# Second adjacency ahead of the first scores, a stack filled from two queues with fewer transfers, one value projection moved: a graph-attention block on one core

## The chip, the core and the metric

The kernel runs on one core of a Trainium2 chip. Its engines are TensorE (PE for matmuls, PEld for the weight loads that go with them), VectorE (DVE), ScalarE (ACT), GpSimd (POOL) and SyncE (SP), which here only issues DMAs. The metric is the device time of one execution in microseconds (us). A row that names SPq or ACTq shows that engine's sequencer issuing a DMA.

## The reference: what is computed

32 graphs of 256 nodes with 384 features, 6 heads of 64 features, and a boolean 256 x 256 adjacency for each graph. For each graph:

```
q, k, v = x @ Wq + bq, x @ Wk + bk, x @ Wv + bv        # split into 6 heads
probs   = softmax(q @ k.T / 8 + where(adj, 0, -9e15))
y       = x + (probs @ v, heads joined) @ Wf + bf
out     = layernorm(y)                                   # over the 384 features
```

All in float32. The kernel gets float32 precision by splitting operands into a high and a low part and adding three products (high by high, high by low, low by high).

## The kernel before, in words

Two graphs are one *pair*, 512 tokens; there are 16 pairs, and `turn(i)` is written for each engine as a list of its instructions in order. The engines meet only through semaphores, so the order within an engine is as written.

A turn has six units `u = 0..5`: feature chunk `c = u // 2` (128 features, two heads) and graph `u % 2`. In one unit TensorE does `scores(i, u)`, takes pieces of projection work from a table, transposes the probabilities of the unit before (`turn_probs`), and after units 1, 3 and 5 multiplies two units' probabilities by v (`times_v`). The table `WORK` lists the pieces in three places of each unit: ahead of `turn_probs`, behind it, and behind `times_v`. A piece `("q", 1, 0, 0)` is kind, how many pairs ahead, number, PSUM bank. Kind x is four 128 x 128 transposes of the input (three such pieces make a pair's x transposed), q and k are nine 512-column matmuls for one feature chunk, v and o nine 384-column matmuls for one token tile. `WORK_FIRST` and `WORK_SECOND` replace the table for pairs 0 and 1, while the pipeline fills; `FIRST` lists what is made before the first scores. A bank is written again only when its last content has been taken (`emptied`).

ScalarE takes a piece first (x and qk: the high part; v: a copy), VectorE then writes the low part. ScalarE also does the exponentials (`exps`), whose four tiles in a unit stand around the pieces of the first place, then the copy of transposed probabilities (`copy_turned`), then the pieces of the second place, then those of the third. GpSimd scales the probabilities (`scale_probs`) and, behind the units 0 and 1 of a turn, builds the next pair's mask from its adjacency (`build_mask`); a mask that waits for its adjacency holds the scaling of the next unit.

The scores need one operand of 128 rows for a head of 64 features. So each head's q and k, high and low, are copied from `qk_flat` into `qk_stack` by DMA (`stack_heads(j, c)`, SP's queue): one half of the partitions gets the rows 0, 1, 2 of `qk_flat` as they stand (one transfer, 64 partitions of 6,144 bytes, 384 KB), the other half rows 3, 2, 1 (three transfers of 64 x 2,048 bytes, 128 KB each). Two heads make a stack: 8 transfers, 1,536 KB, all of a head read from its own 64 partitions. `scores(i, u)` waits for the whole stack (`stacked[c]`) when `u` is even.

SP issues, in order: the inputs and weights, the first adjacency, the bias, the stack (0, 0) [pair, chunk], pair 1's x, the stack (0, 1), Wf, and then for turn 0 the stack (0, 2), pair 2's x, the adjacency of pair 1 (`load_adj`), and pair 1's stacks.

Of the kernel before, what the change touches and what calls it, by code (L numbers as in the profile page):

```python
# [49 lines left out]
def wait(eng, sem, value):  # L50

    if value > 0:
        eng.wait_ge(sem, value)


def graph_attention(nc, x, adj, wq, bq, wk, bk, wv, bv, wf, bf, out):
# [3 lines left out]
    C = D // P  # L60
# [27 lines left out]
    ]  # L88

    WORK_FIRST = [  # L90
# [6 lines left out]
    ]  # L97
    WORK_SECOND = [
# [6 lines left out]
    ]  # L105
    WORK_BEFORE_LAST = WORK[:3] + [
        ([("v", 1, 1, 0)], [], []),
# [10 lines left out]
    ]  # L118

    FIRST = [("x", 0, 5), ("x", 1, 6), ("x", 2, 7), ("q", 0, 0), ("k", 0, 1), ("q", 1, 2), ("k", 1, 0), ("v", 0, 1)]  # L120
    FIRST_X = FIRST[:C]

    LAST_BANKS = (0, 5, 6, 7)
# [4 lines left out]
    def work(i, u, at):  # L128

        special = {0: WORK_FIRST, 1: WORK_SECOND, PAIRS - 2: WORK_BEFORE_LAST, PAIRS - 1: WORK_LAST}  # L130
        for kind, ahead, n, bank in special.get(i.n, WORK)[u][at]:
# [4 lines left out]
    def turns(turn):  # L136

        for n in range(PAIRS):
            turn(Pair(n))

    with ExitStack() as ctx:
# [6 lines left out]
        def sem(name):  # L148
            return ctx.enter_context(nc.semaphore(name))
# [69 lines left out]
        qk_ready = sem("qk_ready")  # L219
        stacked = [sem(f"stacked{n}") for n in range(C)]  # L220
# [30 lines left out]

        halves = [slice(h * HD, (h + 1) * HD) for h in range(2)]

        STACK_DMAS = 8
        flat_words, stack_words = qk_flat[:].bitcast(F32), qk_stack[:].bitcast(F32)

        def stack_count(j):

            return j.count(16 * STACK_DMAS, 16 * STACK_DMAS)

# [10 lines left out]
        def flat_slot(j, n):  # L271

            return (j.par + n) % 2
# [6 lines left out]
        @block.sync  # L280
        def _(sp):
            def load_x(j):

                wait(sp, x_turned, j.plus(-2).count(C, C))
                sp.dma_start(x_raw[:, j.par], x_rows[j.n]).then_inc(x_loaded[j.par], 16)

            def load_adj(j):

                wait(sp, mask_built, j.plus(-2).count(2, 2))
                sp.dma_start(adj_raw[:, j.par], adj_rows[j.n]).then_inc(adj_loaded[j.par], 16)  # L290

            def load_resid(j):

                wait(sp, y_ready, j.plus(-1).count(T, T))
                sp.dma_start(resid[:], x_rows[j.n]).then_inc(resid_loaded, 16)

            def stack_heads(j, c):


                wait(sp, qk_ready, j.count(2 * C, 2 * c + 2))  # L300
                wait(sp, scores_done, j.plus(-1).count(2 * UNITS, 2 * (2 * c + 2)))
                slot = flat_slot(j, c)
                for h in range(2):
                    d, other = halves[h], halves[1 - h]
                    sp.dma_start(stack_words[d, c, h], flat_words[d, slot, 0:3]).then_inc(stacked[c], 16)  # L305
                    sp.dma_start(stack_words[other, c, h, 0], flat_words[d, slot, 3]).then_inc(stacked[c], 16)  # L306
                    sp.dma_start(stack_words[other, c, h, 1], flat_words[d, slot, 2]).then_inc(stacked[c], 16)  # L307
                    sp.dma_start(stack_words[other, c, h, 2], flat_words[d, slot, 1]).then_inc(stacked[c], 16)

            def store(j):  # L310

                wait(sp, normed, j.count(T, T))
                sp.dma_start(out_rows[j.n], y_sb[:, j.par]).then_inc(out_stored[j.par], 16)

            def turn(i):
                if i.n == 0:
                    stack_heads(i, 2)
                if i.n + 2 < PAIRS:
                    load_x(i.plus(2))
                if i.n + 1 < PAIRS:  # L320
                    load_adj(i.plus(1))
                    stack_heads(i.plus(1), 0)
                    if i.n >= 1:
                        load_resid(i.plus(-1))
                    stack_heads(i.plus(1), 1)
                if i.n >= 2:
                    store(i.plus(-2))
                if i.n + 1 < PAIRS:
                    stack_heads(i.plus(1), 2)

            for n in range(2):
                half = slice(n * QT, (n + 1) * QT)
                sp.dma_start(x_raw[:, 0, half], x_rows[0][:, half]).then_inc(first_x_loaded[n], 16)
            sp.dma_start(w_raw[WK], weights[WK]).then_inc(w_loaded[WK], 16)
            sp.dma_start(w_raw[WV], weights[WV]).then_inc(w_loaded[WV], 16)
            load_adj(Pair(0))
            sp.dma_start(bf_row[:], bf.partition_broadcast(P)).then_inc(bias_loaded, 16)
            stack_heads(Pair(0), 0)
            load_x(Pair(1))
            stack_heads(Pair(0), 1)  # L340

            sp.wait_ge(w_ready[WK], 1)
            sp.dma_start(w_raw[WF], weights[WF]).then_inc(w_loaded[WF], 16)

            sp.wait_ge(w_ready[WV], 1)
            turns(turn)
            last = Pair(PAIRS - 1)
            store(last.plus(-1))
            for t in range(T):

                sp.wait_ge(normed, last.count(T, t + 1))
                sp.dma_start(out_rows[PAIRS - 1][:, t], y_sb[:, last.par, t]).then_inc(last_stored, 16)
            for par in range(2):
                sp.wait_ge(out_stored[par], 16 * (PAIRS // 2 - par))
            sp.wait_ge(last_stored, 16 * T)
# [78 lines left out]
        def _(act):  # L434
# [34 lines left out]
            def take(kind, j, n, bank):  # L469
                if kind == "x":  # L470
                    act.wait_ge(x_turned, j.count(C, n + 1))
                    nc.scalar.copy(xt_high[:, n], proj_bank[bank][:]).then_inc(xt_high_ready, 1)  # L472
                elif kind in "qk":
                    act.wait_ge(qk_done, j.count(2 * C, 2 * n + "qk".index(kind) + 1))
                    if kind == "q":

                        if n < 2:
                            wait(act, stacked[n + 1], stack_count(j.plus(-1)))
                        else:
                            act.wait_ge(stacked[0], stack_count(j))  # L480
                    part, column = (0, bq_col) if kind == "q" else (2, bk_col)
                    nc.scalar.activation(qk_flat[:, flat_slot(j, n), part], proj_bank[bank][:], ACT.Identity,  # L482
                                         bias=column[:, n:n + 1]).then_inc(qk_high_ready, 1)
                elif kind == "v":
                    act.wait_ge(v_done, j.count(T, n + 1))
                    nc.scalar.copy(v_sb[:, j.par, n], proj_bank[bank][:, 0:D]).then_inc(v_ready, 1)
# [41 lines left out]
            split_weight(WK)  # L528
            split_weight(WV)
            act.wait_ge(bias_cols_ready, 1)  # L530
            for kind, n, bank in FIRST[C:]:
                take(kind, Pair(0), n, bank)
            turns(turn)
            copy_turned(Pair(PAIRS - 1), UNITS - 1)
# [4 lines left out]
        def _(dve):  # L539
# [122 lines left out]
            dve.wait_ge(bias_cols_ready, 1)  # L662
            for kind, n, bank in FIRST[C:]:
                take(kind, Pair(0), n, bank)
# [14 lines left out]
        def _(pe):  # L679
# [102 lines left out]
            def make_next(pieces):  # L782
                for kind, j, n, bank in pieces:

                    if bank in held:
                        pe.wait_ge(*emptied(*held[bank]))
                    if (kind, j.n, n) == ("v", 0, 0):
                        pe.wait_ge(w_ready[WV], 1)
                    make(kind, j, n, bank)
                    held[bank] = (kind, j, n)  # L790
# [25 lines left out]
            for t in range(T):  # L816
# [9 lines left out]
                bias_turned, 1)  # L826
            make_next((kind, Pair(0), n, bank) for kind, n, bank in FIRST[C:])
            turns(turn)
# [63 lines left out]
```

## Time and profile before

| | us |
|---|---|
| median of 3 runs (731.5 to 732.19) | 732.16 |
| the profiled execution | 732.88 |
| its span, first to last instruction | 731.1 |
| TensorE busy | 707.3 (97%) |
| ScalarE busy | 444.7 (61%) |
| VectorE busy | 391.1 (53%) |
| GpSimd busy | 291.6 (40%) |

The span is 1.78 us shorter than the execution's own time. Busy shares are means over the whole span; the granted TensorE clock is 1.00 when full (2.4 GHz) and 0.50 at its lower level (1.2 GHz). DMA share is the mean busy share of the 16 DMA engines and can pass 1 where packets overlap.

### The profile page before, as it was taken

How to read it: one execution, taken by the hardware profiler on the slowest of the kernel's cores; microseconds unless marked ns; L12 is line 12 of the kernel's file. 1: busy time of each engine (PE TensorE's matmuls, PEld its weight loads, DVE VectorE, ACT ScalarE, POOL GpSimd, SP SyncE). 2: the span in 40 equal slices, each digit the busy share in tenths (PEclk: the TensorE clock that was granted, in tenths of full speed). 3: DMA queues.
4: the chain of work that ended last, by engine and by line, in shares of the span. 5: the costliest groups of instructions: out<-in, count | busy, mean ns of one | idle time of the engine just before them, and what ended most of it. 6: DMA issues, size and time to landing. Idle time of an engine off the chain costs nothing.

```text
span 731.1 us, 13305 instructions
## 1 busy us (share of the span) xinstructions
PE 707.3 (97%) x4533; PEld 613.4 (84%) x4533; DVE 391.1 (53%) x1318; ACT 444.7 (61%) x1221; POOL 291.6 (40%) x522
## 2 busy tenths in 40 slices
PE   8659999999999999999999999999999999999995
PEld 7648788888898888888888888888889888888884
DVE  4225444645564655456555554665556465546576
ACT  4346766575665656566666565757566565656662
POOL 2122333343434434334352534334343443434662
PEclk9889999999999999999999999999999999999998
DMA  6967696577577766766677487757757766666502
GB/s 184 225 134 168 144 208 146 132 169 183 131 191 171 169 177 147 185 153 180 153 176 191 116 191 177 187 131 170 185 129 191 172 165 179 146 142 154 130 30 100
DMA packets 65349, 117.20 MB, mean 160 GB/s; under 512 B 15481, under 2 KB 40706, under 8 KB 65282
## 3 DMA queue, kind: packets, MB, share of 16 engines
q1 hardware_dynamic: 64864, 115.77, 66.1%
q8 instruction: 36, 0.59, 0.3%
q10 hardware_dynamic: 418, 0.59, 0.2%
q14 instruction: 31, 0.25, 0.1%
HBM read 28.25 MB, written 12.58 MB: 56 GB/s over the span
## 4 chain that ended last, share of the span: by engine, by line
PE 91%; ACT 2%; SPq 2%; DVE 2%; DMA 2%; POOL 1%; issue 1%; POOLq 0%; DVEq 0%
PE proj_bank L686 51%; PE score_bank L704 13%; PE ctx_bank L734 12%; PE turned_bank L717 11%; PE proj_bank L747 3%; DMA adj_raw<-in_adj_dram 1%; ACT probs L445 1%; SPq L307 1%; PE turned_bank L815 1%; DVE stats L622 1%; DMA qk_stack<-qk_flat 0%; PE score_bank L840 0%; POOL probs L374 0%; SPq L306 0%; SPq L305 0%
## 5 line engine op out<-in xcount | busy, mean ns | idle before, releaser
L374 POOL TENSOR_SCALAR probs<-probs,inv_col 128x256 f32<-128x256 f32 x384 | 184.8, 502 | 387.2 <-DVE inv_col L568 387.0
L445 ACT ACTIVATE probs<-probs,low_col 128x256 f32<-128x256 f32 x384 | 192.2, 502 | 130.3 <-DVE low_col L560 130.2
L560 DVE CUSTOM_DVE_ANT_0 probs<-score_bank,mask 128x256 f32<-128x256 f32 x384 | 139.6, 419 | 36.5 <-PE score_bank L704 36.4
L605 DVE SCALAR_TENSOR_TENSOR qk_flat<-proj_bank,bias_cols,qk_flat 128x512 fp32r<-128x512 f32 x95 | 70.9, 746 | 109.3 <-ACT qk_flat L482 109.3
L704 PEld LDWEIGHTS score_bank<-qk_stack 128*128 128x128 f32 x768 | 101.9, 190 | 18.5 <-issue 12.3
L704 PE MATMUL score_bank<-qk_stack 128*128 128x256 f32 x768 | 111.5, 288 | 5.6 <-DMA qk_stack<-qk_flat 5.6
L717 PE MATMUL turned_bank<-ident,probs 128*128 128x128 f32 x768 | 100.8, 274 | 7.2 <-POOL probs L374 7.1
L454 ACT COPY probs_t<-turned_bank 128x512 f32<-128x512 f32 x192 | 101.3, 578 | 8.5 <-PE turned_bank L717 8.5
L717 PEld LDWEIGHTS turned_bank<-ident,probs 128*128 128x128 f32 x768 | 89.6, 141 | 15.2 <-POOL probs L374 8.3
L734 PE MATMUL ctx_bank<-probs_t,v_sb 128*64 128x256 f32 x760 | 92.6, 385 | 0.0
L482 ACT ACTIVATE qk_flat<-proj_bank,bias_cols 128x512 fp32r<-128x512 f32 x95 | 64.9, 683 | 39.7 <-PE proj_bank L686 38.5
L686 PE MATMUL proj_bank<-xt_high,w_high 128*128 128x512 f32 x285 | 87.5, 414 | 0.8 <-ACT xt_high L472 0.8
L572 DVE SCALAR_TENSOR_TENSOR ctx_low<-ctx_bank,bias_cols,ctx_high 128x512 fp32r<-128x512 f32 x47 | 35.3, 750 | 89.2 <-ACT ctx_high L458 89.2
L686 PE MATMUL proj_bank<-xt_high,w_low 128*128 128x512 f32 x285 | 81.3, 394 | 0.0
L686 PE MATMUL proj_bank<-xt_low,w_high 128*128 128x512 f32 x285 | 80.9, 392 | 0.0
L734 PEld LDWEIGHTS ctx_bank<-probs_t,v_sb 128*64 128x64 f32 x760 | 50.3, 136 | 31.3 <-issue 10.7
L445 ACT ACTIVATION_READ_ACCUMULATOR probs<-probs,low_col 128x1 f32 x384 | 72.4, 188 | 0.0
L458 ACT ACTIVATE ctx_high<-ctx_bank,bias_cols 128x512 fp32r<-128x512 f32 x47 | 32.4, 689 | 56.9 <-PE ctx_bank L734 56.9
L686 PE MATMUL proj_bank<-w_high,xt_high 128*128 128x384 f32 x192 | 65.9, 343 | 0.0
L686 PE MATMUL proj_bank<-w_high,xt_low 128*128 128x384 f32 x192 | 64.7, 337 | 0.0
L686 PE MATMUL proj_bank<-w_low,xt_high 128*128 128x384 f32 x192 | 64.4, 335 | 0.0
L686 PEld LDWEIGHTS proj_bank<-xt_low,w_high 128*128 128x128 f32 x285 | 54.0, 190 | 12.1
(78 smaller groups left out, 946.5 us busy)
## 6 DMA issues: line engine op xcount, KB each, us to landing
qk_stack<-qk_flat SPq DMA_DIRECT2D x96, 384.0 KB, 4.0
qk_stack<-qk_flat SPq DMA_DIRECT2D x288, 128.0 KB, 3.9
x_raw<-in_x_dram SPq DMA_DIRECT2D x15, 768.0 KB, 5.6
out_dram<-y_sb SPq DMA_DIRECT2D x15, 768.0 KB, 3.4
resid<-in_x_dram SPq DMA_DIRECT2D x14, 768.0 KB, 5.1
adj_raw<-in_adj_dram SPq DMA_DIRECT2D x16, 128.0 KB, 4.9
x_raw<-in_x_dram SPq DMA_DIRECT2D x2, 384.0 KB, 4.9
out_dram<-y_sb SPq DMA_DIRECT2D x4, 192.0 KB, 1.9
```

The source lines that it names most:

```text
L374: nc.gpsimd.tensor_scalar(tile, tile, inv_col[:, at:at + 1], 1.0, ALU.mult, ALU.mult).then_inc(scaled, 1)
L445: nc.scalar.activation(tile, tile, ACT.Exp, bias=low_col[:, at:at + 1], scale=-1.0, accum_out=sum_col[:, at:at + 1]).then_inc(exp_done, 1)
L454: nc.scalar.copy(probs_t[:, turned_slot(i, u), h], turned_bank[h][:]).then_inc(pt_ready, 1)
L458: nc.scalar.activation(ctx_high[:, i.par, c], ctx_bank[:], ACT.Identity, bias=bv_col[:, c:c + 1]).then_inc(ctx_high_ready, 1)
L482: nc.scalar.activation(qk_flat[:, flat_slot(j, n), part], proj_bank[bank][:], ACT.Identity, bias=column[:, n:n + 1]).then_inc(qk_high_read ...
L560: nc.vector.tensor_tensor_reduce(out=probs[:, u % 2, k], in0=score_bank[(2 * u + h) % 3][:, q * S:(q + 1) * S], in1=mask[:, i.par, (u % 2) ...
L572: nc.vector.scalar_tensor_tensor(out=ctx_low[:, i.par, c], in0=ctx_bank[:], scalar=bv_col[:, c:c + 1], in1=ctx_high[:, i.par, c].bitcast(F ...
L605: nc.vector.scalar_tensor_tensor(out=qk_flat[:, slot, low], in0=proj_bank[bank][:], scalar=column[:, n:n + 1], in1=qk_flat[:, slot, high]. ...
L686: last = nc.tensor.matmul(bank_ap, stationary, moving, start=(n == 0), stop=(n == len(terms) - 1))
L704: mm = nc.tensor.matmul(banks[h][:, q * S:(q + 1) * S], qk_stack[:, c, h, 0, rows], qk_stack[:, c, h, part, keys], start=part == 1, stop=p ...
L717: mm = nc.tensor.transpose(turned_bank[h][:, at:at + P], probs[:, u % 2, h * QT + q, k * P:(k + 1) * P], ident[:])
L734: mm = nc.tensor.matmul(bank[d, g * S:(g + 1) * S], v_sb[:, i.par, g * QT + k, feats], probs_t[:, turned_slot(i, u), h, k * S:(k + 1) * S] ...
```

## The change

- `load_adj(Pair(1))` is issued by SP behind the bias, ahead of the first stack, and no longer in turn 0.
- In every stack, the three 128 KB transfers of a head become one of 384 KB whose source runs over the rows 3, 2, 1 with step -1. A stack has 4 transfers instead of 8 (`STACK_DMAS`).
- Of the first stack SP issues only head 0. ScalarE waits for the first q and k (`qk_ready` 2) and issues head 1 from its own queue, between its takes of k (0, 0) and q (0, 1).
- v piece 1 of pair 0 moves from the end of unit 0 into `FIRST`, ahead of the first scores, to bank 2.
- In `WORK_FIRST` unit 1, and in `WORK_SECOND` units 0 and 5, the second x piece moves from the place ahead of `turn_probs` to the one behind it, and the banks alternate anew.

```diff
     WORK_FIRST = [
-        ([("q", 0, 2, 0)], [("k", 0, 2, 1)], [("v", 0, 1, 0)]),
-        ([("v", 0, 2, 1), ("v", 0, 3, 0), ("x", 1, 0, 1), ("x", 1, 1, 0)], [], [("x", 1, 2, 1)]),
+        ([("q", 0, 2, 0)], [("k", 0, 2, 1)], []),
+        ([("v", 0, 2, 0), ("v", 0, 3, 1), ("x", 1, 0, 0)], [("x", 1, 1, 1)], [("x", 1, 2, 0)]),
...
     WORK_SECOND = [
-        ([("v", 0, 3, 1), ("x", 1, 0, 0), ("x", 1, 1, 1)], [], [("x", 1, 2, 0)]),
+        ([("v", 0, 3, 0), ("x", 1, 0, 1)], [("x", 1, 1, 0)], [("x", 1, 2, 1)]),
...
-        ([("v", 1, 3, 0), ("x", 2, 0, 1), ("x", 2, 1, 0)], [], [("x", 2, 2, 1), ("o", -1, 0, 0)]),
+        ([("v", 1, 3, 1), ("x", 2, 0, 0)], [("x", 2, 1, 1)], [("x", 2, 2, 0), ("o", -1, 0, 1)]),
     ]
-    FIRST = [..., ("q", 0, 0), ("k", 0, 1), ("q", 1, 2), ("k", 1, 0), ("v", 0, 1)]
+    FIRST = [..., ("q", 0, 0), ("k", 0, 1), ("q", 1, 2), ("k", 1, 0), ("v", 0, 1), ("v", 1, 2)]
-        STACK_DMAS = 8
+        STACK_DMAS = 4
-            def stack_heads(j, c):
+            def stack_heads(j, c, heads=range(2)):
...
-                for h in range(2):
+                for h in heads:
                     d, other = halves[h], halves[1 - h]
                     sp.dma_start(stack_words[d, c, h], flat_words[d, slot, 0:3]).then_inc(stacked[c], 16)
-                    sp.dma_start(stack_words[other, c, h, 0], flat_words[d, slot, 3]).then_inc(stacked[c], 16)
-                    sp.dma_start(stack_words[other, c, h, 1], flat_words[d, slot, 2]).then_inc(stacked[c], 16)
-                    sp.dma_start(stack_words[other, c, h, 2], flat_words[d, slot, 1]).then_inc(stacked[c], 16)
+                    sp.dma_start(stack_words[other, c, h], flat_words[d, slot, 3:0:-1]).then_inc(stacked[c], 16)
...
                 if i.n + 1 < PAIRS:
-                    load_adj(i.plus(1))
+                    if i.n:
+                        load_adj(i.plus(1))
                     stack_heads(i.plus(1), 0)
...
             sp.dma_start(bf_row[:], bf.partition_broadcast(P)).then_inc(bias_loaded, 16)
-            stack_heads(Pair(0), 0)
+            load_adj(Pair(1))
+
+            stack_heads(Pair(0), 0, (0,))
             load_x(Pair(1))
             stack_heads(Pair(0), 1)
...
             act.wait_ge(bias_cols_ready, 1)
-            for kind, n, bank in FIRST[C:]:
+            for kind, n, bank in FIRST[C:C + 2]:
+                take(kind, Pair(0), n, bank)
+
+            act.wait_ge(qk_ready, 2)
+            d, other = halves[1], halves[0]
+            act.dma_start(stack_words[d, 0, 1], flat_words[d, 0, 0:3]).then_inc(stacked[0], 16)
+            act.dma_start(stack_words[other, 0, 1], flat_words[d, 0, 3:0:-1]).then_inc(stacked[0], 16)
+            for kind, n, bank in FIRST[C + 2:]:
                 take(kind, Pair(0), n, bank)
```

## Rows read from the trace of the kernel before

**Rows 1.** The page, parts 1 and 5: busy us (share); busy, mean ns | idle.
```profile
PE 707.3 (97%) x4533; PEld 613.4 (84%) x4533; DVE 391.1 (53%) x1318; ACT 444.7 (61%) x1221; POOL 291.6 (40%) x522
...
L445 ACT ACTIVATE probs<-probs,low_col 128x256 f32<-128x256 f32 x384 | 192.2, 502 | 130.3 <-DVE low_col L560 130.2
```

**Rows 2.** Waits of PE, whole span: us in total, times, longest.
```profile
PE turned_bank L717 <- POOL probs L374: 7.1, 1, 7.1
PE score_bank L704 <- DMA qk_stack<-qk_flat: 5.6, 1, 5.6
```

**Rows 3.** Chain of waits in time order, 0 to 110 us: start, us, what.
```profile
20.97 3.40 DMA qk_stack<-qk_flat
...
42.03 7.78 DMA adj_raw<-in_adj_dram
...
49.88 0.62 POOL mask L365
...
56.13 0.95 PE score_bank L704 x8
57.09 2.07 PE proj_bank L686 x9
59.16 0.87 PE turned_bank L717 x8
...
72.69 1.57 PE proj_bank L686 x9
...
84.00 0.44 PE proj_bank L747 x4
```

**Rows 4.** Windows by stage: engines' busy us, then PE clock, DMA share, GB/s.
```profile
24.41:33.83 9.42, 9.42 (x35) 8.11 (x36) 2.80 (x11) 3.45 (x10) 1.74 (x4) 0.67 1.04 238
33.83:44.50 10.67, 10.13 (x65) 8.75 (x64) 5.23 (x20) 6.99 (x19) 0.12 (x1) 1.00 1.06 206
...
166.31:209.73 43.42, 43.42 (x284) 37.85 (x283) 24.14 (x84) 27.45 (x76) 17.95 (x32) 1.00 0.69 167
```

**Rows 5.** Timeline around the first stop: start us, us, engine, line, operation.
```profile
13.20 0.69 ACT L482 ACTIVATE qk_flat<-proj_bank,bias_cols 128x512 fp32r<-128x512 f32 x1 [1.30 <-PE proj_bank L686]
13.92 0.75 DVE L605 SCALAR_TENSOR_TENSOR qk_flat<-proj_bank,bias_cols,qk_flat 128x512 fp32r<-128x512 f32 x1 [1.15 <-ACT qk_flat L482]
14.70 0.52 SPq L305 DMA_DIRECT2D qk_stack<-qk_flat  x1
...
15.89 1.38 SPq L307 DMA_DIRECT2D qk_stack<-qk_flat  x1
18.49 0.34 PE L686 MATMUL proj_bank<-w_high,xt_low 128*128 128x384 f32 x1
```

**Rows 6.** Windows of half a us around the first stack (columns as in rows 4).
```profile
15.50:16.00 0.50, 0.50 (x4) 0.42 (x3) 0.04 (x1) 0.43 (x1) 0.00 (x0) 1.00 0.77 160
16.50:17.00 0.50, 0.50 (x4) 0.42 (x3) 0.21 (x1) 0.00 (x0) 0.00 (x0) 1.00 1.02 197
20.00:20.50 0.50, 0.00 (x0) 0.00 (x0) 0.00 (x0) 0.00 (x0) 0.00 (x0) 1.00 1.26 344
23.50:24.00 0.50, 0.00 (x0) 0.00 (x0) 0.00 (x0) 0.00 (x0) 0.00 (x0) 0.74 0.55 58
47.50:48.00 0.50, 0.00 (x0) 0.00 (x0) 0.00 (x0) 0.00 (x0) 0.00 (x0) 0.64 0.85 225
```

**Rows 7.** Window of five us after the input loads (columns as in rows 4).
```profile
10.00:15.00 5.00, 5.00 (x23) 4.13 (x22) 3.04 (x5) 2.59 (x4) 3.49 (x3) 1.00 0.03 7
```

**Rows 8.** Timeline, first scaling and first x pieces.
```profile
32.09 1.86 POOL L374 TENSOR_SCALAR probs<-probs,inv_col 128x256 f32<-128x256 f32 x4 [16.66 <-DVE inv_col L568]
...
40.97 1.06 ACT L454 COPY probs_t<-turned_bank 128x512 f32<-128x512 f32 x2
```

**Rows 9.** Timeline of pair 1, unit 0: the x pieces.
```profile
85.09 0.61 ACT L472 CAST xt_high<-proj_bank 128x512 fp32r<-128x512 f32 x1
85.73 0.69 DVE L599 TENSOR_TENSOR xt_low<-proj_bank,xt_high 128x512 fp32r<-128x512 f32 x1 [1.18 <-ACT xt_high L472]
```

More of the change, by code:

```diff
@@ L90, in graph_attention @@
     WORK_FIRST = [
[2 rows of a table removed]
[6 rows of a table added]
+    ]
+    WORK_SECOND = [
[1 row of a table added]
         ([("q", 1, 0, 0)], [("k", 1, 0, 1)], []),
         ([("q", 1, 1, 0)], [("k", 1, 1, 1)], []),
[2 rows of a table removed]
-    ]
-    WORK_SECOND = [
[6 rows of a table removed]
[3 rows of a table added]
     ]
@@ L118, in graph_attention @@
     ]
-    FIRST = [("x", 0, 5), ("x", 1, 6), ("x", 2, 7), ("q", 0, 0), ("k", 0, 1), ("q", 1, 2), ("k", 1, 0), ("v", 0, 1)]
+    FIRST = [("x", 0, 5), ("x", 1, 6), ("x", 2, 7), ("q", 0, 0), ("k", 0, 1), ("q", 1, 2), ("k", 1, 0), ("v", 0, 1), ("v", 1, 2)]
     FIRST_X = FIRST[:C]
```

12 rows, old and new, of tables (WORK_FIRST, WORK_SECOND) are left out of this document.

## The prediction

> **What bounds the kernel now.** Part 1 of the page comes first: TensorE is busy for 707.3 of 731.1 us and no other engine passes 61% [rows 1]. So what can be won is TensorE's idle time and its time at the lower clock. Its waits say where the idle time lies [rows 2]: two single stops make 12.7 us, one on the first stack's transfers (5.6), one on GpSimd's scaling (7.1). The chain in order of time [rows 3] puts both in the first 52 us and gives their causes: the last transfer of the first stack, issued at 20.97, and the adjacency of pair 1, issued at 42.03, landing 7.78 us later and freeing GpSimd's mask only at 49.88. The windows by stage [rows 4] show what each stop costs afterwards: 24.41 to 33.83 ran at a mean clock of 0.67. Later the engine is full: a turn takes 43.42 us with 43.42 of PE busy at clock 1.00 [rows 4]. So what the first turn gains goes to the end undiminished, unless a later turn loses something.
>
> **The sum is made at one point**, the start of the fourth scores (pair 0, unit 3), which was at 56.13 [rows 3]. T0 is the new start of the first scores.
>
> **Up to T0.** TensorE leaves its last v piece of `FIRST` at 18.49 + 0.34 = 18.83 [rows 5]. The moved v adds 1.57 [rows 3], so it reaches the first scores at 20.40. Its bank 2 must be emptied of q (0, 1), and ScalarE now stands before that take: it ends k (0, 0) at 13.9, waits until VectorE has written the low part at 14.67, and issues two DMAs, each between 0.52 and 1.38 us by SP's issues of the same kind [rows 5]. So q (0, 1) starts between 15.7 and 17.4 instead of at 15.24, and with 0.69 on ScalarE and 0.75 on VectorE the bank is free by 17.2 to 18.9; TensorE asks at 18.83. Behind it wait k (0, 1) and the two v copies, needed only after T0. I take no cost (bounds 0 and 0.1).
>
> The stack is 4 x 384 KB = 1.57 MB. Its data starts at about 15.5, 0.85 behind the issue at 14.70 [rows 5, 6]. Before, eight issues on one queue lasted to 21.6, so the last bytes could not move earlier than that. Now the last issue ends by 16.6. What remains is the rate. While only head 0 moved, all read from one half of the partitions, the engines were full (share 1.02) at 197 GB/s; where the tail of head 0 met the front of head 1 they moved 344 [rows 6]. At 197 the stack takes 8.0 us, at 344 4.6. Two queues put both heads into every engine at once, but if an engine takes their packets in step with its neighbours, all read the same half again. I take the middle, 270 GB/s: 5.8 us, data done at 21.3; as before about 0.6 passes from the last data (some way into 23.50:24.00) to the scores at 24.41 [rows 4, 6]. T0 = 22.0, with 20.7 and 24.2 as ends. Pair 1's x is now issued by SP some 5 us earlier, behind head 0; it shares the engines with the tail of the stack, and the middle rate allows for that.
>
> The Trainium skill, "SBUF — State Buffer", section "Can I just issue two DMAs to hit both halves?", says no: two transfers at once, one on each half of the partitions, were only 6% faster than one. By that rule the stack would move at about 209 GB/s and T0 would be near 23.7; the 344 GB/s in the overlap speaks against it, though for half a microsecond only. It is the page behind the first rival below.
>
> **From T0 to the fourth scores**, all at full clock if the new stop is short. Clock 1.00 lasted 4.7 us into the first stop and 3.0 into the second before it fell [rows 4, 6]; the new stop is 1.6. Work between: three scores at 0.95, four q or k at 2.07, two v at 1.57, three x at 0.44, two turns at 0.87 [rows 3] = 2.85 + 8.28 + 3.14 + 1.32 + 1.74 = 17.3. To it come waits of the new order. In unit 1 the second x piece now follows `turn_probs`, so on ScalarE two exponentials (0.6 each with the read of their sums [rows 1]) and the two copies (1.06 [rows 8]) stand before it: first x done at T0+10.45, exponentials to 11.7, copies to 12.8, x to 13.4, VectorE's low part (0.69 [rows 9]) to 14.2. q (1, 0) wants that bank after the third scores, at T0+12.55: 1.65 of wait, and 0.2 more for the third x piece, which now shares a bank with the first. So the fourth scores start at T0 + 19.2 = 41.2: 56.13 - 41.2 = 14.9 us won. By the stages [rows 4]: 5.6 - 1.6 = 4.0 from the first stop, 9.42 - 6.66 (scores, q, k and v at full clock) = 2.8 from the lower clock behind it, 7.1 from the second stop, less 0.5 in 33.83 to 44.50, which takes 11.15 instead of 10.67; the remaining 1.5 is the lower clock behind the second stop.
>
> **Why the second stop goes whole.** The adjacency needs its 0.8 us of SP issue at about 4.5, while SP has nothing due until 14.70 [rows 5], and its bytes go last behind the input loads, in a stretch whose DMA share is 0.03 [rows 7]. GpSimd then scales unit 0 (1.86 [rows 8]) from T0+5, builds the mask (0.62 [rows 3]) by T0+7.5, and scales unit 1 when its sums are there, done at T0+14.1. TensorE asks at T0+16.3. Nothing is late there. What is next is the second stack: x and 1.57 MB at 197 GB/s behind the first, issued from about 19, done by 30 to 34; third scores at T0+11.6 = 33.6. It fits in the middle case, and with a slow first stack T0 moves along. The third stack, issued at T0+6 behind Wf, lands near 40; q (1, 1) needs it at T0+22.4.
>
> **Behind the fourth scores.** Order unchanged to the end of turn 0. In pair 1 the second x piece moves too. In unit 0 the q behind it now waits for a low part that ends about where the third one did, 85.73 + 0.69 [rows 9]: I take 0.4. In unit 5 the `times_v` in between covers nearly all: 0.3. Bounds for both together 0 and 1.5.
>
> **The merged transfer elsewhere.** SP issues half as many DMAs, off the path. The packets stay 2,048 bytes, since each of the three source rows runs forward; only their order is reversed. The trace of before has no transfer with a negative step: from equal time (0) to the last rival below. I take 0, as its rows are those of the three transfers it replaces.
>
> **Sum.** 14.9 - 0.7 = 14.2 us. On the profiled execution 732.88 - 14.2 = 718.7; it lies 0.7 above the median, so for the median 732.16 - 14.2 = 718.0.
>
> **Rivals.**
> 1. *The two queues serialise.* Both heads at 197 GB/s: T0 = 24.2, 2.2 later: 720.2. If the stop of 3.8 us lets the clock fall, another 2.8 as behind the first stop [rows 4]: 723.0. For it: 1.02 share at 197 [rows 6], engines already full. Against: 344 in the overlap. The rule of the Trainium skill above would give 719.7 here.
> 2. *The new x order costs nothing*, because ScalarE reaches the piece in time: the waits of 1.85 and the 0.7 go, 715.5; with T0 at 20.7 as well, 714.2. For it: idle time of ScalarE, 39% over the span [rows 1]. Against: two exponentials and two copies are written ahead of it.
> 3. *The second stop stays in part.* If scaling, not the mask, is late (sums of unit 1 not ready by T0+14), 1 to 4 us of the 7.1 remain: 719 to 722. For it: GpSimd waited 16.66 us for the first sums [rows 8]. Against: that was the first stop passed on.
> 4. *Slower: the reversed transfer makes the DMA engines the bound*, in every turn. A turn of 43.42 us has a DMA share of 0.69 [rows 4], so 13.5 us are free. Six reversed halves of 384 KB take 2.36 MB / 197 GB/s = 12.0 us of it. Were they to take more than 25.5 (2.1 times as long), stacks would come late; at 2.2 times the 14 turns behind pair 1 lose 1.0 each and the gain is gone; at 3 times 10.5 each: 732 + 147 - 14 = 865. For it: a step no row shows. Against: the unchanged runs of 2,048 bytes.
> 5. *The change doesn't do what it says*: if ScalarE's two issues landed no earlier than SP's, the first stop would keep its 24.4 and only the v is won there, which is rival 1 by another cause; no separate price.
>
> **How the numbers follow.** The forecast has 0.52; rival 1 (with 5) 0.26, a third of it with the clock falling; rival 2 0.10; rival 3 0.08; rival 4 0.04. The forecast's own range is 716.7 to 719.5. The range 715.0 to 723.0 takes in rivals 1 and 3 and most of 2; it leaves out 2 with an early T0, and 4. A measurement of this kernel tells 0.2% (1.5 us) from no change; the cases faster by more than that hold 0.94; 0.02 for no change (rival 4 between 2.1 and 2.3 times, or a lost cover that eats it all), 0.04 for slower.
>
> **What would show it.** T0 between 20.7 and 24.2 and the GB/s of the half microseconds from 16 to 21 (over 300, or 197) decide between forecast and rival 1; clock 1.00 all through 20 to 60 shows the second term. No wait of GpSimd's mask on the adjacency, and TensorE's first `turn_probs` of unit 1 without a stop, show the third. A wait of 1 to 2 us before q (1, 0), released by the low part of x, shows the new order's price. A turn of 43.4 us later and a DMA share near 0.69 refute rival 4. I am wrong in mechanism if the fourth scores start after 45, or if TensorE has a stop of over 2 us on the second or third stack.

## The result and the profile after

| | before | after |
|---|---|---|
| median, 4 runs each, us | 732.01 | 723.31 (722.2 to 723.49) |
| ratio to before | | 0.9879, 95% interval 0.9862 to 0.9896 |
| profiled execution, us | 732.88 | 723.26 |
| its span, us | 731.1 | 721.4 |

The kernel is 8.7 us faster in the medians and 9.6 in the profiled executions, whose run of before lay 0.9 above its median. The forecast was 718.0 with a range of 715.0 to 723.0: the direction was right, the gain two thirds of what was forecast, and the time lies 0.3 above the range.

TensorE's waits of the changed kernel (us in total, times, longest):

```profile
PE score_bank L712 <- DMA qk_stack<-qk_flat: 4.3, 1, 4.3
...
PE proj_bank L694 <- DVE xt_low L607: 1.1, 2, 0.8
PE proj_bank L755 <- DVE xt_low L607: 0.6, 1, 0.6
PE proj_bank L694 <- ACT xt_high L473: 0.4, 1, 0.4
```

The second stop of [rows 2] is gone; the first is still there, 4.3 instead of 5.6, although 1.57 us of v now stand in it. Its end has not moved to an earlier time but to a later one, as the chain of waits in order of time (start, us, what) shows beside [rows 3]:

```profile
15.27 9.31 DMA qk_stack<-qk_flat
24.59 0.04 issue
24.63 2.08 PE score_bank L712 x8
26.71 5.88 PE proj_bank L694 x18
32.59 0.95 PE score_bank L712 x8
33.54 3.14 PE proj_bank L694 x18
...
40.20 0.70 DVE xt_low L607
40.90 0.04 issue
40.94 2.34 PE proj_bank L694 x9
...
46.25 0.95 PE score_bank L712 x8
```

The first scores start at 24.63 (24.41 before), the fourth at 46.25 (56.13 before). The chain now hangs on one transfer, ScalarE's reversed one, issued at 15.27 and 9.31 us under way. The DMA issues of the first stack say why. First both direct transfers (median us from issue to landing), then each queue's two together:

```profile
qk_stack<-qk_flat SPq DMA_DIRECT2D x1, 384.0 KB, 4.0
qk_stack<-qk_flat ACTq DMA_DIRECT2D x1, 384.0 KB, 6.0
...
qk_stack<-qk_flat SPq DMA_DIRECT2D x2, 384.0 KB, 5.7
qk_stack<-qk_flat ACTq DMA_DIRECT2D x2, 384.0 KB, 7.6
```

Both queues issued at 14.67 and 15.26. A median of two is their mean, so the reversed ones took 2 x 5.7 - 4.0 = 7.4 and 2 x 7.6 - 6.0 = 9.2. The four landed at 18.7, 20.7, 22.7 and 24.5: SP's direct, ScalarE's direct, SP's reversed, ScalarE's reversed, 2.0 us apart, and 393 KB in 2.0 us is the 197 GB/s of [rows 6]. The two queues took turns by whole transfers. What each queue moved in four windows shows it (packets, MB, share of the 16 engines; q1 is SP's queue, q10 ScalarE's; 15.5 to 18, 18.5 to 19.5, 19.9 to 21 and 21.8 to 22.5 us):

```profile
q1 hardware_dynamic: 67, 0.39, 85.3%
q10 hardware_dynamic: 2, 0.01, 1.2%
...
q10 hardware_dynamic: 39, 0.20, 77.5%
q1 hardware_dynamic: 8, 0.02, 7.7%
...
q1 hardware_dynamic: 110, 0.22, 104.9%
q10 hardware_dynamic: 1, 0.00, 0.9%
...
q10 hardware_dynamic: 79, 0.16, 105.8%
```

Only where one transfer ended and the next began did both move; 18.0 to 18.5 is such a changeover.

Windows of the changed kernel (engines' busy us, PE clock, DMA share, GB/s), at that changeover, around the stop, for the slow stretch behind it, and for one later turn:

```profile
18.00:18.50 0.50, 0.50 (x5) 0.50 (x4) 0.50 (x2) 0.00 (x0) 0.00 (x0) 1.00 1.33 369
...
20.00:23.00 3.00, 0.36 (x3) 0.04 (x1) 0.00 (x0) 0.48 (x1) 0.00 (x0) 1.00 1.05 207
23.50:24.00 0.50, 0.00 (x0) 0.00 (x0) 0.00 (x0) 0.00 (x0) 0.00 (x0) 0.54 1.01 212
...
24.63:32.59 7.96, 7.96 (x28) 6.71 (x29) 2.30 (x10) 2.76 (x9) 0.30 (x1) 0.64 1.06 241
...
156.64:200.06 43.42, 43.42 (x284) 37.85 (x283) 24.14 (x84) 27.45 (x76) 17.95 (x32) 1.00 0.70 167
```

At the changeover it is 369 GB/s for half a microsecond, in 20 to 23 it is 207 with the DMA engines full; the clock falls at 23.5, 1.1 us before the scores start, and 24.63 to 32.59 runs at a mean of 0.64. The later turn is the turn of [rows 4]: 43.42 us, DMA share 0.70 instead of 0.69.

### The profile page after: what moved, and what is told of

Same layout as the page of the kernel before. It is cut to its first block, busy times and chain, and to the rows that moved or that the text cites. A ratio compares the mean times of both kernels' runs of the same rounds, so it can differ in the third digit from the quotient of the medians.

```text
span 721.4 us, 13113 instructions
## 1 busy us (share of the span) xinstructions
PE 705.6 (98%) x4533; PEld 612.4 (85%) x4533; DVE 390.7 (54%) x1318; ACT 444.2 (62%) x1221; POOL 291.4 (40%) x522
## 3 DMA queue, kind: packets, MB, share of 16 engines
q10 hardware_dynamic: 706, 1.38, 0.7%
## 4 chain that ended last, share of the span: by engine, by line
PE 92%; ACT 3%; DVE 2%; DMA 1%; issue 1%; POOL 0%; POOLq 0%; ACTq 0%; DVEq 0%
PE proj_bank L694 53%; PE score_bank L712 13%; PE ctx_bank L742 12%; PE turned_bank L725 11%; PE proj_bank L755 2%; ACT probs L446 1%; DMA qk_stack<-qk_flat 1%; PE turned_bank L823 1%; DVE stats L630 1%; ACT probs_t L455 1%; ACT xt_high L473 0%; PE score_bank L848 0%; POOL probs L375 0%; DVE xt_low L607 0%; ACT ctx_high L459 0%
## 5 line engine op out<-in xcount | busy, mean ns | idle before, releaser
L694 PEld LDWEIGHTS proj_bank<-xt_high,w_low 128*128 128x128 f32 x285 | 53.9, 189 | 12.0
```

Source lines behind the costliest of these rows:

```text
L694: last = nc.tensor.matmul(bank_ap, stationary, moving, start=(n == 0), stop=(n == len(terms) - 1))
```

## The experiments

The ratio is to runs of the kernel before made beside each group of experiments (its medians there were 731.35, 732.22, 732.34 and 731.93). T0 is the start of the first scores in the profiled execution, and the clock is read there too; the profiled executions of b3 and d2 were the slowest of their four (722.12 and 722.19).

| kernel | us | ratio, 95% interval | T0 | clock behind T0 |
|---|---|---|---|---|
| changed kernel | 723.31 | 0.9879 (0.9862 to 0.9896) | 24.63 | low |
| a1 early adjacency alone | 723.41 | 0.9890 (0.9874 to 0.9906) | 24.30 | low |
| a2 one queue | 723.44 | 0.9892 (0.9875 to 0.9909) | 25.16 | low |
| a3 extra matmuls | 720.64 | 0.9850 (0.9836 to 0.9863) | 24.48 | full |
| a4 all partitions | 718.04 | 0.9815 (0.9801 to 0.9829) | 21.37 | full |
| b1 old x order | 722.61 | 0.9867 (0.9844 to 0.9890) | 24.92 | low |
| b3 more v ahead | 721.18 | 0.9850 (0.9829 to 0.9872) | 24.58 | full, low from 37.5 |
| b4 three rows again | 720.67 | 0.9849 (0.9825 to 0.9873) | 23.96 | full |
| c1 extra matmuls, old x order | 719.80 | 0.9829 (0.9808 to 0.9850) | 24.44 | full |
| d1 small pieces | 721.57 | 0.9842 (0.9823 to 0.9860) | 24.86 | low |
| d2 first stack in three rows | 720.56 | 0.9841 (0.9822 to 0.9860) | 25.34 | low later |
| d3 adjacency and extra matmuls | 721.92 | 0.9858 (0.9842 to 0.9874) | 24.76 | full |
| e1 c1 with the old transfers | 720.80 | 0.9858 (0.9831 to 0.9885) | 24.98 | full |

**a1, the early adjacency alone.** Edit of the kernel before:

```diff
-                    load_adj(i.plus(1))
+                    if i.n:
+                        load_adj(i.plus(1))
...
+            load_adj(Pair(1))
             stack_heads(Pair(0), 0)
```

> The kernel before with pair 1's adjacency issued ahead of the first stack, and nothing else of the change. If the adjacency's stop and the lower clock behind it are all that the change won (theory), the second stop of 7.1 us goes and 1.5 us of lower clock with it: 732.0 - 8.6 = 723.4, equal to the changed kernel within 1 us, and the first scores stay at 24.4. If the queue, the merged transfer, the moved v and the x order together are worth something (rival), this kernel is over 1.5 us slower than the changed one.

723.41, the changed kernel's time. One edit of five gives what the whole change gives: TensorE's only long wait left is the first stack's.

```profile
PE score_bank L706 <- DMA qk_stack<-qk_flat: 5.5, 1, 5.5
PE turned_bank L817 <- POOL ident L422: 1.5, 1, 1.5
PE proj_bank L688 <- ACT xt_high L474: 0.8, 2, 0.4
PE proj_bank L749 <- ACT v_sb L488: 0.8, 1, 0.8
```

**a2, the first stack from one queue.** Edit of the changed kernel:

```diff
-            stack_heads(Pair(0), 0, (0,))
+            stack_heads(Pair(0), 0)
...
-            act.wait_ge(qk_ready, 2)
-            d, other = halves[1], halves[0]
-            act.dma_start(...)    # both
```

> The changed kernel with the whole first stack issued by SP (four merged transfers), none by ScalarE. Theory (the DMA engines take the transfers of the two queues one after another, each limited by the half of the partitions it reads): first scores again at 24.0 to 24.6, time within 0.5 us of the changed kernel. Rival (the second queue did win rate or issue time): first scores over 1 us later, time over 1 us longer.

The time did not change (723.44). T0 came 0.5 later than with two queues (0.6 outside what the theory expected, half of what the rival did), but the clock also fell later, so the slow stretch was shorter. The rate is that of one queue and of two alike (227 GB/s in 20 to 23 against 207). The 0.5 us need not be the queue's: the stack's transfer in a2 holds the instruction load described under d1, that of the changed kernel does not.

**a3, extra matmuls in the stop.** Edit of the changed kernel, behind `FIRST` on TensorE:

```diff
+            for _ in range(22):
+                nc.tensor.matmul(turned_bank[0][:, 0:D], xt_high[:, 0, 0:P], w_high[:, WV, 0], start=True, stop=True)
```

> The changed kernel with 22 extra matmuls of 128 x 384 (0.174 us each, 3.8 us) on TensorE between FIRST and the first scores; their result is not used. If the lower clock behind the first stop is a cost of its own (theory: 2.8 us), the clock stays 1.00 through 20 to 40 us, the first scores stay at 24.6, and the time falls by 2.5 to 3.0. If what follows the stop waits for other engines anyway (rival), the time falls by less than 1.

2.7 us less than the changed kernel, with T0 unmoved. The window 24 to 30 (columns as above) is at full clock:

```profile
24.00:30.00 6.00, 5.62 (x31) 4.80 (x31) 2.30 (x10) 2.92 (x10) 0.47 (x2) 1.00 1.07 265
```

So the lower clock was a cost of its own. What is late next shows in the timeline of TensorE (start, us): the third scores, on the second stack.

```profile
24.48 1.22 PE L712 MATMUL score_bank<-qk_stack 128*128 128x256 f32 x8 [0.38 <-DMA qk_stack<-qk_flat]
37.16 1.21 PE L712 MATMUL score_bank<-qk_stack 128*128 128x256 f32 x8 [0.78 <-DMA qk_stack<-qk_flat]
```

**a4, the first stack over all partitions.** Edit of the changed kernel:

```diff
-            stack_heads(Pair(0), 0, (0,))
+            sp.wait_ge(qk_ready, 2)
+            sp.dma_start(stack_words[:, 0, 0, 0:2], flat_words[:, 0, 0:2]).then_inc(stacked[0], 16)
+            sp.dma_start(stack_words[:, 0, 0, 2], flat_words[:, 0, 2]).then_inc(stacked[0], 16)
...
-            act.dma_start(stack_words[d, 0, 1], flat_words[d, 0, 0:3]).then_inc(stacked[0], 16)
-            act.dma_start(stack_words[other, 0, 1], flat_words[d, 0, 3:0:-1]).then_inc(stacked[0], 16)
+            act.dma_start(stack_words[:, 0, 1, 0:2], flat_words[:, 0, 3:1:-1]).then_inc(stacked[0], 16)
+            act.dma_start(stack_words[:, 0, 1, 2], flat_words[:, 0, 1]).then_inc(stacked[0], 16)
```

> The changed kernel with the first stack's four transfers cut otherwise: each reads and writes all 128 partitions (rows 0 to 1 and 2 forward by SP, rows 3 to 2 and 1 reversed by ScalarE), same 1.57 MB; the first stack's contents are not those of the reference. If half of the partitions is what limits to 197 GB/s (theory), 350 to 400 GB/s from 16 us on, the stack landed by about 21, first scores at 20.5 to 21.5, clock 1.00, and about 6 us less time: 717. If copies within the on-chip memory are limited to 200 GB/s whatever the partitions (rival), first scores at 24.3 to 24.7 and no change.

The first stack then holds other rows than the scores need: a4 leaves out its right contents, and only its time is used. The same number of bytes, still from two queues and a third of them with step -1, moved at 344 GB/s in the first 2.5 us; T0 fell by 3.3 us, the clock held, and 5.3 us went. Window, queues in 16 to 17 us, and chain of a4:

```profile
15.50:18.00 2.50, 2.50 (x14) 2.23 (x13) 0.84 (x2) 1.38 (x2) 0.00 (x0) 1.00 0.90 344
```

```profile
q1 hardware_dynamic: 101, 0.41, 102.6%
```

```profile
15.34 5.99 DMA qk_stack<-qk_flat
21.37 1.21 PE score_bank L713 x8
26.68 0.95 PE score_bank L713 x8
```

In 16 to 17 us SP's transfer moves alone, 0.41 MB in 1 us with the engines full, where one that reads 64 partitions filled them at 197 GB/s [rows 6]. So copies on the chip are not limited to 200 GB/s; a single transfer that spans 64 of the 128 partitions is. The pieces of a4 also have other sizes (512 and 256 KB), and why its rate fell to 216 GB/s in 19.5 to 20.5 us is open. With the turns of the queues above and a2 this is where the forecast rate failed.

**b1, the x order of before.** In `WORK_FIRST` unit 1 (and alike in `WORK_SECOND` units 0 and 5):

```diff
-([("v", 0, 2, 0), ("v", 0, 3, 1), ("x", 1, 0, 0)], [("x", 1, 1, 1)], [("x", 1, 2, 0)])
+([("v", 0, 2, 0), ("v", 0, 3, 1), ("x", 1, 0, 0), ("x", 1, 1, 1)], [], [("x", 1, 2, 0)])
```

> The changed kernel with the second x piece back ahead of turn_probs (pair 0 unit 1, pair 1 units 0 and 5), banks still alternating. Theory (the piece waits on ScalarE behind two exponentials and two copies): TensorE's waits on the x pieces, 2.1 us in the changed kernel (0.6 + 1.1 + 0.4), shrink to 0.8 to 1.2, the time falls by about 1. Rival (the piece then waits for the copy of the v piece before it): the same sum of waits in another place, time within 0.3.

TensorE's waits on this work fell from 2.1 to 1.6 (0.8 on the v copy, 0.8 on the high parts), less than expected. The time is 0.7 lower with overlapping intervals: not settled by itself, but c1 below is 0.8 under a3 by the same edit, with runs that don't overlap (720.42 to 720.94 and 719.70 to 719.91; the intervals of the ratios do). The clock is in b1's time too: in the profiled executions it was low for 3.4 us there (24.45 to 27.87) and for 6.8 in the changed kernel (23.54 to 30.36), and from the first to the second scores 6.5 us passed instead of 7.8 in the timeline. So it is c1 that speaks for the order: the moved x pieces probably cost something, under 1 us.

**b3, v pieces 2 and 3 ahead of the first scores too.**

```diff
-... ("v", 0, 1), ("v", 1, 2)]
+... ("v", 0, 1), ("v", 1, 2), ("v", 2, 0), ("v", 3, 1)]
-([("v", 0, 2, 0), ("v", 0, 3, 1), ("x", 1, 0, 0)], ...
+([("x", 1, 0, 0)], ...
```

> The changed kernel with v pieces 2 and 3 of pair 0 also ahead of the first scores (3.1 us of needed work in the stop instead of extra matmuls). Theory (the second stack, behind pair 1's x on the same DMA engines, is the next limit): clock 1.00 throughout, first scores at 24.5, but TensorE stops about 3 us before the third scores, which start near 37 as with the extra matmuls; time 720.6 within 0.6. Rival (the stack comes in time): third scores at 33 to 34, time near 717.5.

As the theory had it but for the clock: the third scores start at the same 37.16 as in a3, and the time is within its bounds. The wait moved to the second stack, and to an x piece in front of it; with it the clock fell, not before the first scores but at the third (window with the columns above):

```profile
24.58 1.21 PE L712 MATMUL score_bank<-qk_stack 128*128 128x256 f32 x8 [1.07 <-DMA qk_stack<-qk_flat]
34.12 0.66 PE L755 MATMUL proj_bank<-ident,x_raw 128*128 128x128 f32 x4 [1.50 <-DVE xt_low L607]
37.16 1.83 PE L712 MATMUL score_bank<-qk_stack 128*128 128x256 f32 x8 [2.39 <-DMA qk_stack<-qk_flat]
...
37.50:40.50 3.00, 3.00 (x12) 2.62 (x11) 1.47 (x8) 1.31 (x5) 0.00 (x0) 0.50 1.09 218
```

**b4, three transfers of 128 KB for the merged one**, in every stack and on both queues.

```diff
-        STACK_DMAS = 4
+        STACK_DMAS = 8
...
-                    sp.dma_start(stack_words[other, c, h], flat_words[d, slot, 3:0:-1])...
+                    sp.dma_start(stack_words[other, c, h, 0], flat_words[d, slot, 3])...    # and 1 from 2, 2 from 1
```

> The changed kernel with the merged transfer with step -1 cut back into three of 128 KB in every stack, ScalarE's included. Theory (the packets are the same): landing of the first stack and time within 0.7 us of the changed kernel, DMA share of a later turn the same 0.69. Rival (fewer issues do win something, or the reversed transfer costs something): the time differs by over 1 us.

The rival was nearer: 720.67, though its runs spread from 719.85 to 723.87. Window, queues in 20 to 22 us, and TensorE's first stops of b4:

```profile
20.00:23.00 3.00, 1.56 (x9) 1.52 (x9) 1.41 (x2) 1.55 (x3) 0.00 (x0) 1.00 1.08 262
```

```profile
q10 hardware_dynamic: 165, 0.26, 54.1%
q1 hardware_dynamic: 162, 0.27, 52.0%
```

```profile
21.44 0.45 PE L698 MATMUL ctx_bank<-w_high,xt_high 128*128 128x384 f32 x1 [2.55 <-DVE qk_flat L617]
23.96 1.22 PE L716 MATMUL score_bank<-qk_stack 128*128 128x256 f32 x8 [0.69 <-DMA qk_stack<-qk_flat]
```

Transfers of 128 KB from the two queues do overlap, 262 GB/s instead of 207, and the stack came 0.7 earlier. ScalarE's four issues lasted until 19.9, so the moved v waited 2.55 us for the bank of q (0, 1); the one long stop became two short ones, and the clock did not fall. In the same turn, at 58.30, TensorE stops for another 1.38 us, because ScalarE waits 2.51 us for pair 1's first stack, whose transfers SP issues from 44.5 to 51.8; the other kernels have no such stop. Behind the first turn nothing differs (43.42 us and a DMA share of 0.69 in one of b4's).

**c1, extra matmuls and old x order**, the edits of a3 and b1 together.

> The 22 extra matmuls in the first stop and the x pieces back ahead of turn_probs, together. Theory (second stack limits the third scores, so only what the x order wins behind them and in pair 1 is left): 720.6 less 0.3 to 0.8. Rival (the x order is worth its full 1 us here too): 719.5 or less.

719.80, at the lower end of the theory's range: the fastest of all but a4, 3.5 us under the changed kernel and 12.4 under the kernel before in its own group.

**d1, the first stack in six pieces of 128 KB per head.** On c1, with 14 extra matmuls and v piece 1 in bank 3:

```diff
+            sp.dma_start(stack_words[halves[0], 0, 0, 0], flat_words[halves[0], 0, 0]).then_inc(stacked[0], 16)
+            sp.dma_start(stack_words[halves[1], 0, 0, 0], flat_words[halves[0], 0, 3]).then_inc(stacked[0], 16)
...          # rows 1 and 2 alike; head 1 the same from ScalarE
```

> The kernel with extra matmuls and the x pieces ahead of turn_probs (14 extra matmuls now), with the first stack cut into six pieces of 128 KB per head, SP issuing head 0's and ScalarE head 1's, and v piece 1 in bank 3, so that it does not wait for q (0, 1). Theory (two queues overlap only when the transfers are small enough for engines to fall out of step): 250 to 290 GB/s from 16 to 22 us, first scores at 22.5 to 23.5, third scores 1 to 2 us earlier, time 718 to 719. Rival (the rate of the three-row kernel came from another cause, the engines stay at 200 GB/s): first scores at 24.0 to 24.6, time 719.5 to 720.5.

Not as expected. The rate came early (271 GB/s in 16 to 18) and did not last (229 in 20 to 23), and T0 was 24.86:

```profile
16.00:18.00 2.00, 2.00 (x12) 1.80 (x11) 0.00 (x0) 0.00 (x0) 0.00 (x0) 1.00 1.03 271
20.00:23.00 3.00, 2.78 (x17) 2.46 (x15) 1.20 (x2) 1.09 (x3) 0.00 (x0) 1.00 1.04 229
24.50:25.00 0.50, 0.14 (x1) 0.14 (x1) 0.00 (x0) 0.00 (x0) 0.00 (x0) 0.84 1.13 406
```

The last of the pieces sets the landing. By the packets of the trace 97% of the stack had moved by 22.4; its last ten packets, from 22.6 to 23.9, ran one behind the other, each starting as the one before it ended, as on one DMA engine that lags behind the rest. A load of 16 KB of instructions had taken one engine from 19.87 to 20.96; it is queue q8 among the queues of 15 to 24 us:

```profile
q8 instruction: 1, 0.02, 0.8%
```

Such a load falls into the first stack's transfer in a2, d1, d2, d3 and e1, between 18.6 and 22.1 us, and in none of the other kernels. These five have T0 from 24.76 to 25.34; the others have 24.30 to 24.63, apart from a4 and b4, which are earlier, and b1, whose transfers were issued 0.37 later. So the load probably delays T0, by up to 1 us here. No run moved it, so that it is the cause is not shown. The extra matmuls were too few for this T0, and the clock fell.

**d2, the first stack as in the kernel before, but on two queues**, on c1 with 18 extra matmuls and v piece 1 in bank 3.

> As the kernel with small pieces, but the first stack in the cut of the kernel before: per head one transfer of 384 KB, then three of 128 KB; head 0 on SP's queue, head 1 on ScalarE's; 18 extra matmuls. Theory: the two large transfers go one after the other at about 197 GB/s, the small ones overlap at 250 or more; landing between the small pieces and the merged transfers, first scores at 23.3 to 24.0, time 718.5 to 719.7. Rival (the size of the pieces does not matter): first scores and time as with merged transfers, 24.4 and 719.8.

Not as expected either: T0 25.34, later than with merged transfers and than b4 with the same cut. The instruction load took one engine from 21.19 to 22.13 here; 97% of the stack had moved by 22.6, and its last packets ran one behind the other until 24.4. So T0 of d1 and d2 does not tell what the cut of the transfers is worth; only the rates do.

**d3, a1 with 30 extra matmuls.**

> The kernel before with only the early adjacency and 30 extra matmuls (5.2 us) in the first stop: no second queue, no merged transfer, no moved v, old x order. Theory (adjacency and clock are nearly all there is): first scores at 24.3, clock 1.00, 723.4 - 2.8 = 720.6. Rival (the moved v and the rest are worth their 1.6 us once the clock is held): 722 or more.

721.92, 1.5 under a1 instead of 2.8, between the two and nearer the rival's 722. Whether the moved v is worth something once the clock is held is not settled by the times: e1, which has it, is 1.1 lower in the median and 1.4 in the profiled span (718.4 against 719.8), but the ratios to before are equal, with one run of 726.27 among e1's six. In the traces, both at full clock, it is worth the 1.4: the fourth scores start at 44.72 in d3 and 43.36 in e1.

**e1, c1 with the transfers of before** (one queue, 8 transfers in every stack).

> The kernel with 22 extra matmuls and the x pieces ahead of turn_probs, with the transfers of before: the whole first stack from SP's queue, every stack in 8 transfers. What is left of the change is the early adjacency and the moved v. Theory (second queue and merged transfer win nothing, the half of the partitions and the last engine set the landing): first scores at 24.3 to 24.8, time equal to the same kernel with the new transfers (0.983 of before) within 0.1%. Rival (they win something once the clock is held): first scores over 0.5 us later or a stop of over 1 us before the third scores, time over 1 us longer.

720.80 against c1's 719.80. T0 is 0.54 later, just over the rival's 0.5, with an instruction load in e1's transfer and none in c1's, no stop stands before the third scores, and the intervals overlap (0.9831 to 0.9885 and 0.9808 to 0.9850): second queue and merged transfer together are worth between nothing and about 1 us, which is not settled.

## Why the prediction was wrong, step by step

- **What bounds the kernel, and that the gain of the first turn goes to the end: right.** The fourth scores came 9.9 us earlier, the span shrank by 9.7.
- **The second stop goes whole: right.** No wait of TensorE on GpSimd's scaling is left in the changed kernel, and a1 gives 7.9 us by this edit alone in the medians, 9.7 in the spans of the profiled executions (7.1 and the lower clock behind it, 8.6, were expected).
- **T0: the step that failed.** The prediction had 197 GB/s and 344 as ends and took the middle, 270, because two queues "put both heads into every engine at once". The engines took the queues' transfers one after the other, so but for the changeovers they all read the same half of the partitions. T0 was 24.63 instead of 22.0: 2.6 us. The rule of the Trainium skill ("SBUF — State Buffer", "Can I just issue two DMAs to hit both halves?") held here for transfers of 384 KB: the four landings lie 2.0 us apart. For pieces of 128 KB it did not quite, with 262 GB/s in b4. The 344 GB/s in [rows 6] was real but lasted only while one transfer gave way to the next, as the 369 of the changed kernel did; averaging it with 197 gave a transition the weight of a steady state.
- **The clock: failed as a consequence.** The new stop was put at 1.6 us and was 4.3; the clock fell at 23.5. From the first to the second scores took 7.96 us where the prediction had 5.1: 2.9 us. a3 shows it apart: 2.7 us back by holding the clock, T0 unmoved. (The 4.7 and 3.0 us of full clock that the prediction read for the stops of before end at the starts of half-microsecond windows; by the trace the clock fell 4.9 and 3.2 us in.)
- **ScalarE's issues: right.** They took 0.57 and 1.36 us, q (0, 1) was taken at 16.68, and TensorE's moved v did not wait.
- **Waits of the new x order: right in kind, a little too large.** q (1, 0) waited for the low part of x as described, 0.8 us, after a chain from 36.7 to 40.9 through two exponentials and two copies. From the second to the fourth scores 13.66 passed, 14.1 were forecast. Pair 1 lost 0.2 instead of 0.7.
- **The merged transfer costs nothing: right for the later turns** (DMA share 0.70 against 0.69, same turn), so rival 4 is refuted. In the first stack it is not neutral: whole transfers of 384 KB alternate, and b4's smaller ones overlapped (0.26 and 0.27 MB from the two queues in the same 2 us).
- **The second stack: no stop here, but its landing was put too early.** a3 and b3 wait for it until 37.16; 30 to 34 were forecast.

Put together on the profiled executions: 14.2 forecast - 2.6 (T0) - 2.9 (clock) + 0.4 (x in turn 0) + 0.5 (pair 1) = 9.6, the measured difference. It is rival 1 with the clock falling, T0 24.2 and 723.0, in both its terms. That rival had been given about 1 in 12, though every row of a steady transfer spoke for it.

## What to carry to other kernels

A second queue did not shorten transfers of 384 KB here: the DMA engines were already full (share 1.0) and took them in turn. Look first whether they are full, and whether the rate then is that of half the partitions. Here a cut over all partitions gave far more than the second queue (3.3 us of T0 in a4), though a4's cut does not carry the contents that the scores need. Do not take the mean of a steady rate and of a short overlap; take the steady one until an experiment shows otherwise. A stop of TensorE also costs the stretch behind it at the lower clock, so when a stop is shortened, see in the trace whether the clock then holds; idle matmuls in it were worth 2.7 us in a3, with T0 where it was. When a transfer lands late though its mean rate is high, as in d1, look whether its last packets run one behind the other.

## What the runs showed of the hardware

- Four transfers of 384 KB from two queues, issued in pairs, landed 2.0 us apart in turn; 128 KB transfers from the same two queues ran side by side at 262 GB/s (b4) and 271 (d1) for 2 to 3 us, but did not always land earlier (T0 23.96, 24.86 and 25.34 in b4, d1, d2).
- A load of 16 KB of instructions took one DMA engine for 0.9 to 1.3 us. In the five kernels where it fell into the first stack's transfer, T0 was 24.76 or later; in d1 the last ten packets of the stack ran alone for 1.3 us.
- The same number of bytes over all 128 partitions moved at 344 GB/s in the first 2.5 us (a4), over 64 at 197 [rows 6].
- The stretch between TensorE's stop and the fall of its clock from 2.4 to 1.2 GHz was not constant: 4.9 and 3.2 us in the kernel before (it fell at 23.75 and 47.64, inside the windows of [rows 6]), 3.2 in the changed kernel, 2.1 in d1 (at 24.84), while b4's stop of 2.55 passed without a fall. In d2 it fell after the engine had started again at 25.34:

```profile
24.00:25.00 1.00, 0.00 (x0) 0.00 (x0) 0.00 (x0) 0.00 (x0) 0.00 (x0) 1.00 1.12 359
...
26.00:28.00 2.00, 2.00 (x10) 1.69 (x9) 1.47 (x8) 1.05 (x5) 0.00 (x0) 0.70 0.96 198
```
